# A graph network on one core: the zeroing of the node sums moves from GpSimd to DMAs of the sync queue

## The edit

GpSimd no longer clears. A block of 128 x 264 zeros is written to DRAM once in the first node stage. In the second node stage the sync engine copies it over each tile of `acc`; in the third, it also copies 858 bytes a partition of it over the tile's part of `s3`. GpSimd's small operation ahead of each clear (`carry_wait(1)`) goes too.

```diff
+    zero_dram = nc.dram_tensor("zero_dram", (P, ROW), F32, kind="Internal").ap()
@@ sync engine
+                def store_zeros(t, b, h):
+                    if static(t) and t == ZEROS_STORED:
+                        sp.wait_ge(pre_v, PV_REL)
+                        sp.dma_start(zero_dram, flags[:].rearrange("p b f e -> p (b f e)")[:, 0:ROW]).then_inc(zero_stored, 16)
+
+                def clear(t, b, h):
+                    if static(t) and t == 0 and l == 1:
+                        sp.wait_ge(zero_stored, 16)
+                    sp.wait_ge(acc_read, t + ((l - 1) * TILES + 1))
+                    if l == 2:
+                        sp.dma_start(s3[:, bass.ds(t, 1), :, :].rearrange("p o s c -> p (o s c)"),
+                                     zero_dram.bitcast(BF16)[:, 0:3 * WIN]).then_inc(s3_zero, 16)
+                    sp.dma_start(acc[:, bass.ds(t, 1), :].rearrange("p o r -> p (o r)"), zero_dram).then_inc(acc_zero, 16)
+
                 if l == 2:
-                    tiles(sp, (load, 0), (load_res, 4), (store, 12), (keep, 10), ring=8)
+                    tiles(sp, (load, 0), (load_res, 4), (store, 12), (keep, 10), (clear, 8), ring=8)
                 elif l == 3:
                     tiles(sp, (load, 0), (store, 11), ring=8)
                 elif l == 0:
-                    tiles(sp, (load, 0), (store, 6), ring=4, apart=APART)
+                    tiles(sp, (load, 0), (store, 6), (store_zeros, 0), ring=4, apart=APART)
                 else:
-                    tiles(sp, (load, 0), (store, 5))
+                    tiles(sp, (load, 0), (clear, 1), (store, 5))
@@ GpSimd
-                def clear(t, b, h):
-
-                    if not (static(t) and t == 0 and l == 1):
-                        pool.wait_ge(acc_zero, t + (l - 1) * TILES)
-                    pool.wait_ge(acc_read, t + ((l - 1) * TILES + 1))
-                    carry_wait(1)
-                    if l == 2:
-                        nc.gpsimd.tensor_copy(s3[:, bass.ds(t, 1), :, :].rearrange("p o s c -> p (o s c)"),
-                                              zeros[:, 0:1].to_broadcast([P, 3 * WIN])).then_inc(s3_zero, 1)
-                    nc.gpsimd.tensor_copy(acc[:, bass.ds(t, 1), :].rearrange("p o r -> p (o r)"),
-                                          zeros[:, 0:1].to_broadcast([P, ROW])).then_inc(acc_zero, 1)
...
-                if l == 2:
-                    pool.wait_ge(edge_done, 2)
...
-                    tiles(pool, (biased, 0), (clear, 0), (self_sum, 4))
-                else:
-                    tiles(pool, (clear, 0))
+                    tiles(pool, (biased, 0), (self_sum, 4))
@@ VectorE
-                    dve.wait_ge(s3_zero, TILES)
+                    dve.wait_ge(s3_zero, 16 * TILES)
...
-                    dve.wait_ge(acc_zero, l * TILES)
+                    dve.wait_ge(acc_zero, 16 * l * TILES)
```

More of the change, by code:

```diff
@@ L242, in gnn_program @@
         middle_done = sem("middle_done")
+        zero_stored = sem("zero_stored")
         s3_zero = sem("s3_zero")
@@ L1670 @@
 REL_TURNED, REL_COPIED, REL_STORED = OWN + 13, OWN + 13, OWN + 12
+ZEROS_STORED = OWN + 18
 SRC_TURNED, SRC_COPIED, SHIFTED = OWN + 14, OWN + 14, OWN + 16
```

## The program it belongs to

```python
# one GATv2 layer; x: 6250 x 256, 4 heads of 64
xl, xr = x @ Wl, x @ Wr
e = leaky_relu(xl[src] + xr[dst], 0.2)
logits = einsum('ehc,hc->eh', e, att)
ex = exp(logits - segment_max(logits, dst)[dst])
out = segment_sum(xl[src] * (ex / (segment_sum(ex, dst)[dst] + 1e-16)), dst) + b
# whole
h = GATv2(elu(GATv2(x)))
x = layernorm(x + h)
x = layernorm(x + GAT(x))      # 8 heads of 32, additive scores of source and destination
```

## Where the time went without the edit

| | before |
|---|---|
| median of 3 runs | 3949.49 us (3946.87 to 3949.5) |
| the profiled execution's span | 3947.8 us |
| PE / DVE / POOL / ACT busy | 3511.2 / 3297.8 / 2764.6 / 1276.5 us |
| queue q1 (the sync engine's DMAs) | 148096 packets, 177.74 MB |
| second node stage, 1400 to 1450 us, 50 us | DVE 44.97 us, PE 34.70, POOL 31.15, DMA share 0.24, 73 GB/s |
| third node stage, 2650 to 2700 us, 50 us | PE 48.49 us, DVE 37.45, POOL 22.34, DMA share 0.72, 223 GB/s |

### Its profile

How to read it: one execution, slowest core, us unless ns; L and a number is a source line. 1 busy time by engine, 2 the same in 40 slices (tenths; PEclk the granted TensorE clock), 3 DMA queues, 4 the chain that set the end, 5 groups by cost and what they waited for, 6 DMA issues and landing times. The chain is left out here.

```text
span 3947.8 us, 114879 instructions
## 1 busy us (share of the span) xinstructions
PE 3511.2 (89%) x30761; PEld 2579.6 (65%) x30762; DVE 3297.8 (84%) x9999; ACT 1276.5 (32%) x4356; POOL 2764.6 (70%) x3039
## 2 busy tenths in 40 slices
PE   7799999999999678999999999978687787887876
PEld 5577777777776456777777777756455454555544
DVE  7788888888888885888888888886688888888887
ACT  4433333333333463333333333324111111111113
POOL 5777777777775557777777777723777777777760
PEclk9999999999999899999999999989799999999898
DMA  4444444444443225444444444436455455555544
GB/s 118 131 133 137 136 132 136 135 131 136 137 133 94 64 69 141 137 136 130 137 135 132 135 136 136 130 105 196 137 143 146 138 144 142 144 141 144 141 122 131
DMA packets 279450, 520.89 MB, mean 132 GB/s; under 512 B 98430, under 2 KB 165160, under 8 KB 279352
## 3 DMA queue, kind: packets, MB, share of 16 engines
q0 software_dynamic: 120320, 338.39, 31.7%
q1 hardware_dynamic: 148096, 177.74, 14.6%
q10 hardware_dynamic: 10936, 3.62, 0.4%
HBM read 484.05 MB, written 35.46 MB: 132 GB/s over the span
## 5 line engine op out<-in xcount | busy, mean ns | idle before, releaser
L713 POOL DMA_INDIRECT gathered<-table,idx x2496 | 2500.6, 1002 | 789.5 <-issue 535.3
L1150 PE MATMUL pS<-gathered,Dm 128*128 128x264 f32 x4992 | 1688.7, 422 | 105.8 <-DVE Dm L1565 57.9
L1552 DVE TENSOR_TENSOR acc_mem<-acc_mem,pS 128x264 f32 x2496 | 1043.9, 418 | 141.6 <-PE pS L1150 106.7
L1089 PE MATMUL pZ<-DT,x 128*128 128x128 bf16 x9984 | 1090.8, 221 | 13.8 <-DVE DT L1512 11.4
L1089 PEld LDWEIGHTS pZ<-DT,x 128*128 x9984 | 875.0, 99 | 324.5 <-issue 50.6
L898 ACT ACTIVATE reluT<-pZ 128x256 f32<-128x256 f32 x1664 | 638.7, 384 | 1125.6 <-PE pZ L1095 1105.1
L1150 PEld LDWEIGHTS pS<-gathered,Dm 128*128 128x128 f32 x4992 | 798.3, 201 | 236.3 <-DVE gathered L1583 104.3
L1095 PE MATMUL pZ<-ident,gathered 128*128 128x128 f32 x3328 | 935.5, 281 | 12.0 <-DMA gathered<-table,idx 11.7
L1583 DVE TENSOR_TENSOR gathered<-gathered 128x256 f32<-128x256 f32 x2496 | 940.3, 417 | 2.5 <-ACT gathered L890 1.2
L1565 DVE TENSOR_TENSOR Dm<-pS,rel_items 128x256 f32<-128x256 f32 x1239 | 514.0, 415 | 0.0
L1095 PEld LDWEIGHTS pZ<-ident,gathered 128*128 128x128 f32 x3328 | 471.4, 142 | 16.7 <-DMA gathered<-table,idx 15.3
(11 more groups left out here) (242 smaller groups left out, 3208.0 us busy)
## 6 DMA issues: line engine op xcount, KB each, us to landing
DT<-rel_dram SPq DMA_DIRECT2D x156, 512.0 KB
gathered<-table,idx POOLq DMA_INDIRECT x2496
table<-xls SPq DMA_DIRECT2D x147, 132.0 KB, 1.8
flags<-flag_dram SPq DMA_DIRECT2D x416, 32.0 KB
flags<-flag_dram SPq DMA_DIRECT2D x52, 256.0 KB
gathered<-table SPq DMA_DIRECT2D x98, 132.0 KB, 2.1
gathered<-in_x SPq DMA_DIRECT2D x98, 128.0 KB, 2.2
hx_dram<-gathered SPq DMA_DIRECT2D x49, 128.0 KB, 1.8
```

The source lines that it names most:

```text
L713: nc.gpsimd.indirect_dma_start(out=G[:, b, i, :], out_offset=None, in_=tab[l], in_offset=bass.IndirectOffsetOnAxis(ap=idx[:, b, i:i + 1], ...
L1089: mm = nc.tensor.matmul(z_slot(i)[:, half], x3[:, bass.ds(tk[i], 1), s, half].rearrange("p o c -> p (o c)"), moving, start=(s == 0), stop= ...
L1150: nc.tensor.matmul(pS[:, i % 4, 0:ROW], Dm[:, i % 8, :], G[:, at[0], at[1], :], start=True, stop=True).then_inc(seg_done, 1)
L1552: link(v.tensor_tensor(acc_at(n), acc_at(n), pS[:, n % 4, 0:ROW], ALU.add))
```

## A guess before measuring

It took the sync queue's issues to bound the third node stage and VectorE to be busiest in the second: 3949.5 + 29 + 6 + 1 - 6 = 3979.5 us, predicted as 3980 us, range 3962 to 3995.

## Measured

New time over old: 1.0101, so slower.

The changed kernel takes 3990.22 us (median of 4 runs, 3988.22 to 3992.91) against 3949.22 us beside it: ratio 1.0101, 95% interval 1.0089 to 1.0113, so 41 us slower. The profiled executions' spans are 3986.4 and 3947.8 us.

The account below looks back on a forecast made before the run.

Parts of the forecast that it names:

- one step of the wrong sign: Second node stage: without the clearing copy VectorE's L1428 waits less for GpSimd, 0.12 us a tile, 6 us saved in 49 tiles.
- What bounds the third node stage: Third node stage: the sync queue's issues, four a tile without a wait between them, set the pace, not GpSimd or VectorE.
- The loop: Third node stage's loop, three times eight tiles: two more DMAs a tile at 0.61 us each, 29 us more.
- The unrolled part: Third node stage's unrolled code: some 12 tiles hold six issues, 2.9 us against about 2.4 us, 6 us more.
- The end: Emptying end of the third node stage: about 1 us more.
- GpSimd's two other operations: Second node stage: they still collide with the same VectorE instructions, so only 0.12 us a tile was taken as saved.

## Looking back

### Why the prediction was nearly right in the sum, with one step of the wrong sign

It forecast 3980 us (3962 to 3995); 3990.22 us were measured, 41 us above before instead of 30.5. The main cause is that two more DMAs for each tile were put on the sync engine's queue, whose issues already set the pace of the third node stage: that stage took 35.1 us longer. Of the 10.5 us by which the forecast loss was too small, 8.0 lie in the second node stage, which was forecast 6 us shorter and became 2.0 us longer.

**What bounds the third node stage: right.** The prediction read the sync engine's queue as the limit, because its four issues per tile followed each other without a wait and ScalarE waited for late stores. The runs bear this out. The stage took 141.8 us before and 176.9 after. With each of its clearing DMAs cut to 16 of 128 partitions it still took 174.9 us; with the same DMAs issued by GpSimd it took 149.3 us. The Trainium skill, "DMA: Bandwidth & Descriptors", section "Issuing engines are not separate DMA queues", says that issuing from several engines saves only the issuing sequencer's time, "which is usually small relative to the DMA itself". The first half agrees with these runs. As to the second, an issue was indeed short beside the DMA, 0.5 to 0.6 us from start to start against 1.9 to 2.2 us to landing; but landings of several DMAs overlap and the issues of one queue do not, so that with six of them for each tile the issue time was the pace of the stage.

**Its size: right as a sum, less so in the parts.** The loop was to cost 29 us more. From the queue's first issue in the loop (2667.00 before, 2680.72 after) to the first behind it (2726.32 and 2764.57), 24 tiles took 59.3 us and then 83.85: +24.5. Six issues were 3.49 us a tile on average, not 3.7, as the one that clears `acc` follows the one of `s3` after 0.48 us and not 0.61. The unrolled part was to cost 6 us more. From VectorE's first sum over a tile in the stage to the loop it was 47.95 and then 57.1 us: +9.2; here clears are issued for 16 tiles, where the prediction reckoned with 12. The end was to cost 1 us more; from the loop to the last `xls` it went from 24.2 to 25.7 us, +1.5. Together that is 35.2 us against 36. That the sum is so close is partly luck, since one term was 4.5 us too high and another 3.2 us too low.

**The second node stage: wrong in sign.** The step was that VectorE's L1428 (783 ns) waits for GpSimd and that "with the copy gone part of that ends", which would save 6 us. The stage became 2.0 us longer. Its combines, from VectorE's first operation on the first tile's sums to the last tile's, became 5.1 us longer (175.4, then 180.5), and what lies behind them 3.0 us shorter (14.8, then 11.8). VectorE and GpSimd do block each other. Two things were read wrongly.

The first is what L1428 met. In the kernel before it began while GpSimd's bias addition (L666) ran at 37 of the 49 tiles and took 0.84 us there on average; beside the copy it began at 10 tiles and took 0.64; with its way free it took 0.43. So the copy cost it about 2 us in all (10 x 0.21), and the bias addition, which stays, the rest. L1433, which the prediction compares it with, took its 0.41 us at 34 tiles beside GpSimd's small operation and copy: there the copy was the one that gave way, 0.61 us instead of 0.40.

The second is the order. The prediction let GpSimd's two other operations stay where they were, but the copy had stood between them and kept the second one back. This is a tile of the kernel before (timeline):

```profile
1407.32 0.85 DVE L1428 SCALAR_TENSOR_TENSOR gathered<-gathered 128x256 f32<-128x256 f32 x1
...
1407.85 0.38 POOL L626 TENSOR_TENSOR pool_pad<-zeros 128x1 f32<-128x1 f32 x1
...
1408.09 0.41 DVE L1433 SCALAR_TENSOR_TENSOR gathered<-gathered 128x256 f32<-128x256 f32 x1
1408.16 0.61 POOL L639 COPY acc_mem<-zeros 128x264 f32 x1
...
1408.73 0.72 POOL L673 TENSOR_TENSOR gathered<-xls,gathered 128x256 f32<-128x256 f32 x1
```

And this is one of the kernel after, where L1426, L1431 and L1433 are L1428, L1433 and L1435 of before, and L668 and L675 are L666 and L673:

```profile
1403.34 0.73 POOL L668 TENSOR_TENSOR gathered<-gathered,bias 128x256 f32<-128x256 f32 x1 [2.07 <-DVE gathered L1394]
...
1403.50 0.85 DVE L1426 SCALAR_TENSOR_TENSOR gathered<-gathered 128x256 f32<-128x256 f32 x1
...
1404.03 0.91 POOL L675 TENSOR_TENSOR gathered<-xls,gathered 128x256 f32<-128x256 f32 x1
...
1404.27 0.94 DVE L1431 SCALAR_TENSOR_TENSOR gathered<-gathered 128x256 f32<-128x256 f32 x1
...
1405.37 0.42 DVE L1433 TENSOR_REDUCE rises<-gathered 128x256 f32 x1
```

L1426 ends after L668 has ended, L675 after L1426, and L1431 after L675: each takes 0.19 to 0.53 us longer than when it has its way free (L1426 and L1431 0.41 to 0.43, L675 0.72). L1431 took 0.94 us or a little more at 44 of the 49 tiles; in the kernel before, the same operation did so at 10. Over the whole stage L1431 cost VectorE 18.1 us more and L1426 2.7 more, while its operations L1424 and L1391 cost 5.5 and 5.9 less: 9.4 us more in all. A kernel that kept the clearing DMAs in this stage and put a useless copy of the same size in the old place brought these four durations to within 11 ns of those of before, and the combines to 174.5 us. That shows the cause.

The Trainium skill, "SBUF — State Buffer", section "Who interferes with whom", has the pair of ports that VectorE and GpSimd share as an exclusive lock, and has a VectorE instruction with two SBUF inputs contend with a GpSimd instruction that reads SBUF. The trace agrees, as of two that overlap the later one lasts beyond the end of the earlier. The same section has a `tensor_reduce` of VectorE never contending on this chip. In the kernel before it took 419 to 421 ns at all 49 tiles, though it overlapped GpSimd's second addition at 34 of them.

**What is open.** The two node stages make up 37.1 of the 38.6 us between the two spans. A kernel with the change in the second node stage alone was 5.8 us above before, of which the stage shows 2.0; with the useless copy added it was 3.6 us above, although the stage was 1.0 us shorter than before. The second edge stage took 1132.3 us in the trace of before and 1133.6 to 1135.5 in the five others, but runs of the kernel before scatter from 3945.45 to 3955.9 us, so one trace of it does not settle whether this is the change's. No run was made to find out.

### What to carry to other kernels

Before work is handed to "idle" DMA, look at the queue that issues it: if its issues stand back to back in the stage, each further one lengthens the stage by about its issue time (here 24.5 us for the 48 more in the loop, 0.51 us each, and as much with an eighth of the bytes), and the busy share of the DMA engines (0.70 here) does not show it. An operation taken off an engine lets those behind it start earlier; where that engine blocks another one, look at what the next operation will then meet. In this kernel the third node stage took 141.8 us with its clears on GpSimd, which had nothing else to do there, and 176.9 us with them on the sync queue.

### What the runs showed of the hardware

- A DMA of 128 KB or so issued by the sync engine took 0.48 to 0.63 us from issue to issue in the steps of the hardware loop shown above, and about 0.49 us in unrolled code; in the loop the two clears, cut from 107.2 and 132.0 KB to 13.4 and 16.5 KB, took 0.48 and 0.61 us to the next issue, against 0.48 and 0.62 whole.
- GpSimd issued the clearing DMAs in 0.54 us each beside the sync queue's four; together they filled the DMA engines to 0.96 at 298 GB/s, where landings took 3.8 to 4.5 us instead of 1.9 to 2.2.
- VectorE's scalar-tensor-tensor on 128 x 256 numbers took 0.41 us, and 0.85 or 0.94 us when it began while an addition of GpSimd on as many numbers was running; beside GpSimd's copy of 128 x 264 zeros it took 0.64 us when the copy had begun first, and 0.41 us when it had begun first itself.
